# Attention and expert layers in one kernel: a clear removed, large loads moved, and masks and tables made on other engines

**Profiler page.** The page is one execution under the profiler, slowest core; times in us unless marked ns, Lnnn a source line. Parts: engine busy times, 40 slices in busy tenths (PEclk is TensorE's granted clock), DMA queues, the critical chain, the costliest instruction groups (busy, mean ns, idle before and its releaser), DMA issues.

```text
span 123.1 us, 1598 instructions
## 1 busy us (share of the span) xinstructions
PE 109.5 (89%) x492; PEld 71.3 (58%) x496; DVE 69.3 (56%) x193; ACT 30.5 (25%) x48; POOL 37.6 (31%) x38
## 2 busy tenths in 40 slices
PE   6835999996999999999794979999999999999980
PEld 2202144553665344542561668888888888888860
DVE  4699249996587576498225563254555424544222
ACT  4021240000667633973132520000022000002220
POOL 8693005996400000998003699000000000000000
PEclk9995589998599999999999999999999999999999
DMA  3939997989055270725999000000000000000002
GB/s 83 361 142 150 117 279 248 204 369 341 37 122 226 48 296 1 244 99 128 423 421 389 8 0 0 3 0 5 0 0 0 0 0 5 0 0 0 0 0 85
DMA packets 5014, 14.87 MB, mean 121 GB/s; under 512 B 784, under 2 KB 1872, under 8 KB 3856
## 3 DMA queue, kind: packets, MB, share of 16 engines
q1 hardware_dynamic: 5008, 14.79, 38.8%
HBM read 13.12 MB, written 0.26 MB: 109 GB/s over the span
## 4 chain that ended last, share of the span: by engine, by line
PE 73%; DVE 9%; DMA 6%; issue 4%; ACT 3%; POOL 2%; SPq 1%; DVEq 0%
PE ps L701 69%; DMA q_stack<-m_part 4%; DVE xn L506 3%; DMA xs<-in_x 2%; DVE stats L498 1%; PE ps L716 1%; PE ps L784 1%; POOL rstd L411 1%; POOL rstd L383 1%; ACT pT L455 1%; DVE junk L550 1%; PE ps L861 1%; DVE mv L501 1%; SPq L356 1%; DVE q_part L523 1%
## 5 line engine op out<-in xcount | busy, mean ns | idle before, releaser
L701 PE MATMUL ps<-w,picked 128*128 (+1 forms) x152 | 34.8, 380 | 0.6 <-DVE picked L677 0.6
L701 PEld LDWEIGHTS ps<-w,picked 128*128 128x128 f32 x152 | 28.5, 190 | 4.7 <-issue 1.0
L677 DVE SCALAR_TENSOR_TENSOR picked<-pair_r,hT 128x256 f32 (+1 forms) x38 | 16.4, 432 | 19.1 <-PE ps L701 18.0
L550 DVE CUSTOM_DVE_ANT_0 junk<-ps,mask 128x512 bf16<-128x512 f32 x32 | 20.4, 683 | 6.1 <-PE ps L701 6.1
L455 ACT ACTIVATE pT<-ps 128x1024 f32<-128x1024 f32 x16 | 16.1, 1021 | 12.8 <-PE ps L701 12.5
L701 PE MATMUL ps<-q_stack,k_stack 96*128 96x512 f32 x32 | 13.7, 513 | 1.1 <-DMA q_stack<-m_part 1.1
L701 PE MATMUL ps<-k_stack,q_stack 96*128 96x512 f32 x32 | 13.9, 479 | 0.2
L701 PE MATMUL ps<-warm 128*128 128x512 bf16 x33 | 11.5, 459 | 1.2 <-DVE warm L509 1.2
L389 POOL TENSOR_SCALAR maskT<-adjT_i 128x512 bf16<-128x512 int32 x4 | 7.7, 1926 | 9.8 <-DMA adjT_i<-in_adjT 9.6
L701 PE MATMUL ps<-la,hT 128*128 128x256 f32 (+1 forms) x48 | 9.7, 346 | 0.6 <-DVE hT L689 0.6
L701 PE MATMUL ps<-maskT,ident_b 128*128 128x512 bf16 x29 | 9.3, 401 | 0.4 <-ACT pT L455 0.2
(11 more groups left out here) (107 smaller groups left out, 110.5 us busy)
## 6 DMA issues: line engine op xcount, KB each, us to landing
w<-in_wr SPq DMA_DIRECT2D x8, 1024.0 KB, 5.3
la<-in_late SPq DMA_DIRECT2D x1, 1478.0 KB, 7.1
adj_i<-in_adj SPq DMA_DIRECT2D x1, 1024.0 KB, 7.6
adjT_i<-in_adjT SPq DMA_DIRECT2D x1, 1024.0 KB, 7.8
k_stack<-k_part SPq DMA_DIRECT2D x3, 256.0 KB, 5.8
ea<-in_early SPq DMA_DIRECT2D x1, 483.0 KB, 4.1
q_stack<-q_part SPq DMA_DIRECT2D x3, 128.0 KB, 3.7
xs<-in_x SPq DMA_DIRECT2D x1, 256.0 KB, 3.1
```

The lines of the kernel that those rows point to most:

```text
L550: nc.vector.tensor_tensor_reduce(junk[:, n % 2, :], ps[:, BANK_OF["unit", n], :], mask[:, c, :], 1.0, FLOOR, ALU.add, ALU.max, maxima[:, p ...
L677: nc.vector.scalar_tensor_tensor(picked[:, n % 3], pair_r[:, bass.ds(t * P, P)].unsqueeze(1).to_broadcast([P, KH, P]), float(i), hT[l][:, ...
L701: return nc.tensor.matmul(o, a, b, start=start, stop=stop, skip_group_check=True, tile_position=pos)
```

**Starting point.**

| what | us |
|---|---|
| time, median of 3 runs (lowest, highest) | 124.99 (123.51, 126.67) |
| the profiled execution: its time, its span | 125.0, 123.1 |
| TensorE busy, VectorE busy, ScalarE busy, GpSimd busy | 109.5, 69.3, 30.5, 37.6 |
| mean granted TensorE clock, 12 to 24 us; 24 to 30 us; 30 to 44 us | 0.82; 1.00; 0.88 |
| routing on VectorE, from its start at 47.76 us to the end of slot | 1.46 |
| the four z of the second normalization, all together | 1.37 |
| one maximum on VectorE in a full sequence; one value addition | 0.61; 0.68 |
| the four maskT, the four gather, the four scatter operations on GpSimd | 7.7; 6.3; 6.5 |
| DMA share of 16 engines, 12 to 24 us; 24 to 30 us | 1.01; 0.96 |

**Task.**

```python
def graph(x, h_neigh, adj, Wq, bq, Wk, bk, Wv, bv, Wo, bo, E):      # 512 tokens, D = 128, 8 heads of 16
    msg = h_neigh[None] + E[adj]
    q, k, v = heads(layernorm(x) @ Wq.T + bq), heads(msg @ Wk.T + bk), heads(msg @ Wv.T + bv)
    scores = where(adj == 0, -1e9, q k / sqrt(16))
    attn = where(adj == 0, 0, softmax(scores))
    return (attn v) @ Wo.T + bo

def experts(x, route_id, Wi, bi, Wr, br, Ws, bs, Wo, bo):           # 16 experts, 2 layers, 256 wide
    h = relu(x @ Wi.T + bi)
    for l in range(2):
        h = relu(h @ Ws[l].T + bs[l] + (h @ Wr[l, route].T + br[l, route]) + h)
    return h @ Wo.T + bo                                            # route: one of 64 ids for 8 tokens each

x = x + graph(x, ...)
x = x + experts(layernorm(x), ...)
```

**Change tried.** q_stack is no longer cleared; both products of a pair read 48 and 50 rows of the stacks in place of 96. adjT is loaded behind the query copies, the late table and the biases behind the maxima rows of the first pair, and two weight parts behind each pair's rows, those of the second layer included. The routing ids and a small table come in on ScalarE's queue. `slots` runs on VectorE before the first normalization, `firsts` behind the mask, `past` behind the first pair's maxima. ScalarE makes maskT, as 1 where there is no edge and 0 elsewhere, and the identity that it is multiplied by holds the large negative number. VectorE makes gather and scatter, the former from a copy of iota in PSUM, and slot_r is formed by four products with slot itself. Buffers are placed anew.

```diff
-SROWS = 96
+SROWS = MROW + 2
+SCATTER_AFTER = 8
...
-            sp.wait_ge(stack_rows, 2)
-            sp.dma_start(adjT_i[:], adjT.rearrange("(c p) n -> p c n", p=P)).then_inc(adjT_in, 16)
             sp.dma_start(ma[:], middle).then_inc(middle_in, 16)
             sp.wait_ge(q_high, 1)
             stack_queries(0, 0)
...
             stack_queries(1, 1)
-            sp.dma_start(la[:], late).then_inc(late_in, 16)
-            sp.dma_start(route_t[:], route_tok).then_inc(route_in, 16)
-            sp.dma_start(route_r[:], route_row.to_broadcast([P, GR])).then_inc(route_in, 16)
+            sp.dma_start(adjT_i[:], adjT.rearrange("(c p) n -> p c n", p=P)).then_inc(adjT_in, 16)
             for p in range(MP):
                 for n in range(2):
                     sp.wait_ge(m_low if n else m_high, p + 1)
                     sp.dma_start(q_stack[MROW + n:MROW + n + 1, 2 * p:2 * p + 2, :].bitcast(F32),
                                  m_part[:, p, n, :].bitcast(F32)).then_inc(m_stacked, 16)
                 if p == 0:
+                    sp.dma_start(la[:], late).then_inc(late_in, 16)
                     sp.dma_start(br_s[:], br).then_inc(bias_in, 16)
                     sp.dma_start(bs_s[:], bs.to_broadcast([E, L * HID])).then_inc(bias_in, 16)
-                load_weights(0, p)
-            sp.wait_ge(exp_psum, STEPS)
-            for n in range(WPARTS):
-                load_weights(1, n)
+                load_weights(p // 2, p % 2 * 2)
+                if p == MP // 2:
+                    sp.wait_ge(maskT_ready, C)
+                    sp.wait_ge(mask_ready, 1)
+                load_weights(p // 2, p % 2 * 2 + 1)
...
-            nc.gpsimd.memset(k_stack[0:SROWS, :, :].bitcast(F32), -1.0).then_inc(stack_rows, 1)
+            nc.gpsimd.memset(k_stack[2 * DH:SROWS, :, :].bitcast(F32), -1.0).then_inc(stack_rows, 1)
...
-            nc.gpsimd.memset(q_stack[0:SROWS, :, :].bitcast(F32), 0.0).then_inc(stack_rows, 1)
             pool.wait_ge(early_in, 16)
-            nc.gpsimd.tensor_copy(ident_b[:], ident).then_inc(ident_b_ready, 1)
-            pool.wait_ge(adjT_in, 16)
-            for a in range(C):
-                nc.gpsimd.tensor_scalar(maskT[:, a, :], adjT_i[:, a, :], 0.0, NEG,
-                                        ALU.is_equal, ALU.mult).then_inc(maskT_ready, 1)
+            nc.gpsimd.tensor_scalar(ident_b[:], ident, NEG, 0.0, ALU.mult, ALU.add).then_inc(ident_b_ready, 1)
...
+            act.dma_start(ta[:], tables).then_inc(tables_in, 16)
+            act.dma_start(route_t[:], route_tok).then_inc(route_in, 16)
+            act.dma_start(route_r[:], route_row.to_broadcast([P, GR])).then_inc(route_in, 16)
...
-            act.wait_ge(stack_rows, 2)
...
+            act.wait_ge(adjT_in, 16)
+            for a in range(C):
+                nc.scalar.activation(maskT[:, a, :], adjT_i[:, a, :], ACT.Relu, bias=1.0, scale=-1.0)\
+                    .then_inc(maskT_ready, 1)
...
+                if s == PAIRS_AFTER:
+                    act.wait_ge(middle_in, 16)
+                    act.wait_ge(max_read, MP * UNITS)
+                    nc.scalar.activation(ps[:, 0, :], m_("iota"), ACT.Identity).then_inc(iota_psum, 1)
...
             nc.vector.tensor_scalar(msgT[:], e_("hnT"), ea[:, a:a + 1], None, ALU.add).then_inc(msgT_ready, 1)
+            slots()
             dve.wait_ge(rstd_ready, 1)
...
-            link(nc.vector.tensor_scalar(mask[:], adj_i[:], 0.0, NEG, ALU.is_equal, ALU.mult))
+            nc.vector.tensor_scalar(mask[:], adj_i[:], 0.0, NEG, ALU.is_equal, ALU.mult).then_inc(mask_ready, 1)
+            dve.wait_ge(mask_ready, 1)
+            firsts()
...
             pair_max(0)
+            dve.wait_ge(middle_in, 16)
+            nc.vector.tensor_scalar(past[:, :], m_("iota")[:, :], first[:, :], None, ALU.is_ge).then_inc(past_ready, 1)
             pair_max(1)
             pair_max(2)
             pair_max(3)
             maxima_low(3)
-            routing()
             normalize(0)
+            pair_table()
+            dve.wait_ge(slot_ready, 1)
+            dve.wait_ge(iota_psum, 1)
+            nc.vector.tensor_tensor(gather[:], ps[:, 0, :].unsqueeze(1).to_broadcast([P, C, N]),
+                                    slot[:].unsqueeze(2).to_broadcast([P, C, N]), ALU.is_equal).then_inc(gather_ready, 1)
             biases()
-            pair_table()
...
+                    if n == SCATTER_AFTER:
+                        dve.wait_ge(slot_r_ready, 1)
+                        for c in range(C):
+                            ins = nc.vector.tensor_scalar(scatter[:, c, :], slot_r[:], t_("row_no")[:, c:c + 1], None,
+                                                          ALU.is_equal)
+                        ins.then_inc(scatter_ready, 1)
...
-            mm(ps[:, 2, :], ones_r[:], slot_d[:].rearrange("p c n -> p (c n)")).then_inc(slot_r_psum, 1)
+            for c in range(C):
+                ins = mm(ps[:, 2, c * P:(c + 1) * P], slot[:, c:c + 1].to_broadcast([P, P]), ident)
+            ins.then_inc(slot_r_psum, 1)
```

More of the change, by code:

```diff
@@ L58 @@
 EARLY = {}
+TABLES = {}
 MIDDLE = {}
@@ L72 @@
                                    ("wq", QROWS), ("bq", 1)])
-MIDDLE_W = _columns(MIDDLE, [("wv", G * P), ("bv", G * P)])
-LATE_W = _columns(LATE, [("wo", D), ("bo", D), ("iota", N), ("tile_of", N), ("row_no", C), ("group_of", C), ("in_group", 1),
-                         ("cap", 1), ("wi", HID), ("bi", KH), ("ws", L * KH * HID), ("fwo", KH * D), ("fbo", D)])
+MIDDLE_W = _columns(MIDDLE, [("wv", G * P), ("bv", G * P), ("iota", N)])
+TABLES_W = _columns(TABLES, [("groups", GR), ("row_no", C), ("group_of", C), ("in_group", 1), ("cap", 1)])
+LATE_W = _columns(LATE, [("wo", D), ("bo", D), ("tile_of", N), ("wi", HID), ("bi", KH), ("ws", L * KH * HID), ("fwo", KH * D), ("fbo", D)])
 RING = []
@@ L96, with gnn_ffn_kernel @@
 PAIRS_AFTER = 12
+SCATTER_AFTER = 8
 STORED = [slice(0, C - 1), slice(C - 1, C)]
 ACCBANK = [4, 0]
-def gnn_ffn_kernel(nc, x, early, middle, late, adj, adjT, route_tok, route_row, br, bs, wr, out):
+def gnn_ffn_kernel(nc, x, early, tables, middle, late, adj, adjT, route_tok, route_row, br, bs, wr, out):
     with ExitStack() as ctx:
@@ L111, in gnn_ffn_kernel @@
         ea = sb("ea", [P, EARLY_W])
+        ta = sb("ta", [P, TABLES_W])
         ma = sb("ma", [P, MIDDLE_W])
@@ L114, in gnn_ffn_kernel @@
         warm = sb("warm", [P, N], BF16)
[L116 to L119, removed]
         mask = sb("mask", [P, C, N], BF16)
@@ L127, in gnn_ffn_kernel @@
         half = sb("half", [P, C])
[L128 to L132, removed]
-            pass
[L134 to L137, removed]
+        with nc.sbuf_tensor("xn", [P, C, D], F32) as xn, nc.sbuf_tensor("xnT", [P, N], F32) as xnT, \
+                nc.sbuf_tensor("msgT", [P, N], F32) as msgT, nc.sbuf_tensor("junk", [P, 2, N], BF16) as junk:
+            pass
+        gather = sb("gather", [P, C, N], F32R)
+        v = sb("v", [P, C, G * P])
         with nc.sbuf_tensor("q_part", [P, 2, N], F32R) as q_part, nc.sbuf_tensor("k_part", [P, 2, N], F32R) as k_part:
             pass
-        zT_part = sb("zT_part", [P, 2, N], F32R)
         wi_part = sb("wi_part", [P, 2, HID], F32R)
-        sb("rest_of_k_part", [P, 2, N - HID])
+        oT = sb("oT", [P, N])
+        on = sb("on", [P, C, D])
+        bias = sb("bias", [E, L * HID])
         m_part = sb("m_part", [UNITS, MP, 2, P], F32R)
         maxima = sb("maxima", [P, MP, 2, C])
-        oT = sb("oT", [P, N])
         den = sb("den", [P, G, C, HG])
         rden = sb("rden", [P, G, C, HG])
-        on = sb("on", [P, C, D])
-        onT = sb("onT", [P, N])
         x_bo = sb("x_bo", [P, C, D])
-        x2 = sb("x2", [P, C, D])
-        x2_bo = sb("x2_bo", [P, C, D])
-        z = sb("z", [P, C, D])
         route_t = sb("route_t", [P, C], I32)
@@ L170, in gnn_ffn_kernel @@
         window = sb("window", [1, PAIRS], I32)
-        slot_d = sb("slot_d", [P, C, P], F32R)
-        slot_r = sb("slot_r", [P, N])
         br_s = sb("br_s", [E, L * HID])
         bs_s = sb("bs_s", [E, L * HID])
-        bias = sb("bias", [E, L * HID])
         bias_part = sb("bias_part", [P, 2, L * HID], F32R)
-        with nc.sbuf_tensor("q_stack", [P, H, N], F32R) as q_stack, nc.sbuf_tensor("k_stack", [P, H, N], F32R) as k_stack:
+        with nc.sbuf_tensor("adj_i", [P, C, N], I32) as adj_i, nc.sbuf_tensor("adjT_i", [P, C, N], I32) as adjT_i:
             pass
@@ L181, in gnn_ffn_kernel @@
         w.insert(0, sb("w0", [P, E * KH * HID]))
+        with nc.sbuf_tensor("q_stack", [P, H, N], F32R) as q_stack, nc.sbuf_tensor("k_stack", [P, H, N], F32R) as k_stack:
+            pass
+        scatter = sb("scatter", [P, C, N], F32R)
+        hT = [sb(f"hT{l}", [P, KH, N]) for l in range(L + 1)]
+        zT_part = sb("zT_part", [P, 2, N], F32R)
+        hs_part = sb("hs_part", [P, 2, C, HID], F32R)
         with nc.sbuf_tensor("pT", [P, SLOTS, 2, N], F32) as pT:
@@ L186, in gnn_ffn_kernel @@
         hs = sb("hs", [P, C, HID])
```

(69 more changed lines are left out.)

**Estimate beforehand.** The prediction took the opening's normalization and projections, then the first maxima rows' transfer, to set the time. Terms of -0.3 us to the first score, +0.4 us for tables and -0.6 us for the clock gave -0.5 us: 124.5 us, range 121 to 127.8 us.

**After the run.** New time over old: 1.162, so slower.

The changed kernel takes 144.16 us (median of 4; 143.34 to 154.48) against 124.31 us for the kernel before: 1.162 times as long, 95% interval 1.149 to 1.175. That is 19.9 us more, where 124.5 us was forecast. The typical executions show the same trait: mean granted clock 0.88 over a span of about 142 us, against 0.96 to 0.97 over 122 us before. Twice the missing share of the span gives an estimate of the time at half clock: 34 us, against 7 to 10 us before.

What follows compares the result with a forecast made beforehand.

Steps and rivals of the forecast that it cites:

- The prediction's sum: Opening up to the first score: later adjT and maskT against a shorter first maxima transfer, -0.3 us, about 2 us either way.
- the half-clock stretch: TensorE at half clock after its first wait: this stretch may shrink, sized at -0.6 us.
- The clear beside xn: Opening normalization on VectorE: 3.52 us beside GpSimd's 3.51 us clear of q_stack; without it four xn take 0.7 us.
- the slot computation: VectorE in the opening: about 1.0 us of its 1.46 us comes in front of the four xn.
- An earlier xnT: Opening: xnT about 2 us earlier, projections perhaps 1.5 us sooner, query part near 13 us instead of 16.99 us.
- adjT lands at 22.6 us: Before the first maxima copy: adjT at 22.6 us, maskT done at 25.3 us, row leaving near 25.7 us, not 24.08 us.
- The first transfer: First maxima rows, no late table ahead: 4.81 us shrinks to about 2 us; first score near 29.5 us against 29.76 us.
- Scatter fits behind three picked buffers: Behind the scores, on VectorE: making scatter there fits behind three picked buffers, with no time added for it.
- gather and slot_r cost 0.4 us: Behind the scores: gather on VectorE and four fp32 products for slot_r add about 0.4 us.
- The strongest way to slower: Second pair's maxima rows queue behind late table and two weight parts; scores stall 3 us, 128 us; over 2% slower: 0.22.

**Why the prediction was wrong.**

The forecast was 124.5 us, in 121 to 127.8 us; the kernel took 144.2 us. Two causes carry the 19.9 us: new waits, which let TensorE's clock fall, and narrow products, behind which it stays low and which cost time at full clock too. With 96 rows and the clears put back into the changed kernel, the excess fell from 19.9 to 12.5 us; with adjT's load put back in its early place as well, to 7.4 us. Of the rest, 4.9 us lie between the first and the last exp (31.0 against 26.1 us), where TensorE waits 3.2 us for the maxima rows of the second pair, and 1.3 us behind the last exp.

**Main cause, first half: new waits ahead of the scores.** With only the loads moved and maskT on ScalarE, all else as before, the kernel took 133.3 us against 124.5 us. In ScalarE's program the copy of the first maxima now stands behind four maskT, and these wait for adjT: it came at 29.8 us instead of 23.8 us. The transfer that this was to shorten stalls one pair later, behind the late table and the weights. The prediction's sum had the shorter transfer pay for the wait, -0.3 us for both; with the loads and maskT alone the two together cost 8.7 us.

**Main cause, second half: products over 48 and 50 rows.** In the changed kernel the clock fell behind the wait for the first maxima and stood at 1.2 GHz from 30 to 69 us, with TensorE busy for 38.6 of those 39 us; with 96 rows it was back at 2.4 GHz about 7 us after the same wait. This is the step of the prediction that failed: it took the row count as free and had no term for it, and it let the half-clock stretch shrink by 0.6 us. The runs showed the 7.4 us in its place, and 4 us at an equal clock when the rows alone were taken from the kernel before. The Trainium skill, "TensorE: Matmul & The Clock Gate", "What's actually happening", says that the gate follows how busy the engine has been. By busy time alone the clock should have come back; the measurement decides, and says that here 21.00 busy us of 21, 9.5 of them over narrow products, did not raise it. The ends of products are modelled in the profile, though, and a busy stretch also holds the time in which products wait for their weights, which is longer with few rows: at full clock two masks, two scores and one maximum took 1.42 us with few rows and 1.15 us with 96. Whether the clock stayed low for the rows themselves or for the thinner stream of products isn't shown.

Point by point:

- *The clear beside xn costs 3.5 us, and four xn need 0.7 us.* Right in kind: the four took 1.1 to 1.2 us without it. But the slot computation was put at 1.0 us in front of xn. It also waited for its row of ids, which landed at 8.2 to 8.3 us on the second queue, and so xn started at 9.6 to 9.7 us. The query part came no sooner than before (17.00 against 16.99 us; 17.68 us in the other profiled execution).
- *An earlier xnT brings everything forward, the query part to 13 us.* With few rows kept, the slots moved behind the query part and the three small loads on the first queue, it came at 11.81 us, and that bought nothing: the key copies landed at 17.0 us, the first maxima product stayed at 17.6 us, and the kernel took 147.6 and 150.1 us. The prediction followed the chain of the kernel before and didn't ask what stood close behind it.
- *adjT lands at 22.6 us, maskT ends at 25.3 us, the first maxima row leaves near 25.7 us.* The mechanism is right and the time 4.4 us short: adjT was issued at 21.5 us and not at 17.3 us, as the query part wasn't early, and took 6.2 us and not 5.3 us.
- *The first transfer shrinks from 4.81 us, so the first score starts near 29.5 us.* It left the chain, but the first exp came at 36.2 us with the loads moved alone, and at 37 us in the changed kernel, against 30.8 us. The 29.5 us also had no full working: VectorE's 5.0 us were added to a start that isn't named.
- *TensorE's half-clock stretch may shrink by 0.6 us.* The worst miss. The clock fell in the new wait, and with few rows it stayed low for 39 us and more.
- *Scatter fits behind three picked buffers; gather and slot_r cost 0.4 us.* Too small: scatter's 1.29 us on VectorE stood on the chain, the first layer's pairs took 19.6 us with the tables moved and rows back, against 18.8 us, and the part behind the last exp 1.3 to 1.4 us more in all.
- *The strongest way to slower: the second pair's rows behind 2 MB of weights and the late table, 3 us, 128 us.* This came true in size with rows and adjT put back: TensorE was idle for 3.20 us. The changed kernel itself had no such wait; its TensorE, at half clock, was still busy with other products. The 128 us lay beyond the range's own end of 127.8 us.

What isn't shown: how much of the changed kernel's excess is the clock and how much the lost overlap of weight loads. With few rows alone, executions with the clock at 0.972 and 0.960 took 4.1 and 5.9 us more, and those at 0.854 18.5 to 18.7 us more. An estimate from mean clocks: a typical execution of the changed kernel spent some 27 us more at half clock than the seven of the kernel before, so up to 13 us of the 19.9 us can be the clock. Neither a row count between 50 and 96 nor a changed kernel with maskT behind the first maxima copy was tried, and in the run with the loads moved alone the late table and maskT moved together with adjT.

**What to carry to other kernels.**

In this kernel a matmul over fewer rows wasn't cheaper in time; it cost the early load of its weights under a wider neighbour, and after a wait the clock stayed low. Rows of zeros may be worth their clear. Before work is put on an engine, look for the small urgent step that will stand behind it, and give that step the place. Freeing a transfer from one large load gained nothing here, since another large load was issued ahead of the next such transfer. And when the first link of a chain is shortened, read the runner-up's arrival (here the keys at 17.0 us) before counting the gain.

**What the runs showed of the hardware.**

- The granted clock didn't follow the profile's busy time alone: it stood at 0.50 over 21 us with TensorE busy for 21.00 us, over products of 48 and 50 rows between others; with 96 rows in the same places it was back at 1.00 after about 7 us. With 48 and 50 rows and no wait of TensorE it stood at 1.00 for 42 us.
- Weights of a product over 50 rows began to load 0.53 us after a pair of products over 128 rows had started, those over 96 rows 0.23 us after. The load itself took 184 ns over 48 rows and 197 ns over 96. The Trainium skill, "TensorE: Matmul & The Clock Gate", "LDWEIGHTS (loading the stationary operand)", says that a load's time goes by its columns and not by its rows; the trace agrees within 7%.
- With three small loads on a second queue, the last of them, a broadcast row of 32 KB issued at 1.65 us, landed 6.4 to 6.8 us later. The adjacency, on the first queue, took 8.9 to 13.8 us in the four profiles that had this second queue, and 6.2 to 7.6 us in the four without it, one of them with the three small loads behind it on the first queue (7.6 us).
